# A convolution's prologue in its own layout, and the pass boundaries of a streaming matrix kernel

## What was changed

- Prologue: x is loaded with 4 quadrants of 8 images as 128 partitions (a channel each). Statistics are taken per channel, and a small matmul averages the two channels of a group. The normalised x goes into a padded tile in SBUF, and the 3x3 convolution reads it there as nine taps in 32x32 tiles, 16 at a time, in two halves of the images. The 1x1 convolution reads a flat copy, which is also what is stored to DRAM. f is stored and read back in two halves; the transfers are issued by SyncE.
- Buffers: piece 0 of a slab has places of its own, and the head doesn't use them. So piece 0 of slab 1 is loaded right behind the head, and piece 0 of slab 2 ahead of the end of the head's products. The whole head now waits for both product2 parts of the slab before.
- Pass end: chunks 5 and 6 of the next head are transposed ahead of g; TensorE moves g bank by bank and signals each; the first two updates of f no longer wait for the last banks of g, whose move stands behind the first chunks of the next product1.
- The run of waits ahead of TensorE's first matmul has 256 instead of 142.

```diff
-FILL = [71, 12, 12, 12, 12]
+FILL = [128, 12, 12, 12, 12]
...
-        slab = [slabs[:, i * XS * QUARTER:(i + 1) * XS * QUARTER] for i in range(BUFS)]
+        REST = XS * (QUARTER - BANK)
+        FIRST = XS * BANK
+        rest = [slabs[:, i * REST:(i + 1) * REST] for i in range(BUFS)]
+        first_piece = [slabs[:, BUFS * REST + i * FIRST:BUFS * REST + (i + 1) * FIRST] for i in range(BUFS)]
...
-        def piece_of(b, n, xs=XS):
-
-            return slab[b][:, xs * STARTS[n]:xs * (STARTS[n] + WIDTHS[n])]
+        def piece_of(p, b, n, xs=XS):
+
+            if xs == HEAD_XS:
+
+                at = XS * (STARTS[4] - BANK) if n == 4 else xs * (STARTS[4] if n == 5 else STARTS[n])
+                assert n == 4 or at + xs * WIDTHS[n] <= XS * (STARTS[4] - BANK)
+                return rest[b][:, at:at + xs * WIDTHS[n]]
+            if n == 0:
+                return first_piece[(b - p) % 2]
+            return rest[b][:, XS * (STARTS[n] - BANK):XS * (STARTS[n] + WIDTHS[n] - BANK)]
...
# SyncE, prologue
-            sp.dma_start(x_in_rows, x_in.rearrange("b (g c) h w -> (b g) (c h w)", g=GN_GROUPS)
-                         .rearrange("(t p) c -> p t c", p=P)).then_inc(x_loaded, 16)
-            for n in range(PIECES):
-                load_head(0, n)
+            for k in range(QUADS):
+                sp.dma_start(x_raw[k * C:(k + 1) * C].rearrange("p (i s) -> p i s", s=HW), x_images[k]
+                             ).then_inc(x_loaded, 16)
+            load_head(0, 0)
+            sp.wait_ge(xn_flattened, 1)
+            for k in range(QUADS):
+                sp.dma_start(xn_images[k], xn_flat[k * C:(k + 1) * C].rearrange("p (i s) -> p i s", s=HW)
+                             ).then_inc(xn_stored, 16)
+            for h in range(2):
+                sp.wait_ge(conv_relu, QUADS + 2 * h)
+                if h == 1:
+                    sp.wait_ge(relu_dve, 2)
+                for r in range(QUADS):
+                    sp.dma_start(f_images[r, h], f0_pad[r * C:(r + 1) * C, h::2]).then_inc(f0_stored, 16)
+            sp.wait_ge(f0_stored, 16 * 2 * QUADS)
+            for part in range(2):
+                cols = slice(0, 2 * BANK) if part == 0 else slice(2 * BANK, QUARTER)
+                for q in range(QUADS):
+                    sp.dma_start(f0_rows[q * Q:(q + 1) * Q, cols], f_quarters[q][:, cols]).then_inc(f0_loaded[part], 16)
+            sp.wait_ge(res_done, QUADS)
+            for k in range(QUADS):
+                sp.dma_start(res_images[k], x_raw[k * C:(k + 1) * C].rearrange("p (i s) -> p i s", s=HW)
+                             ).then_inc(res_stored, 16)
+
+            load_piece(1, 0, 1, 0)
             sp.wait_ge(f_ready, 6)
...
# SyncE, passes
                 if p > 0:
-                    load_step(first, lambda n: load_head(b, n))
-                    load_slab(1, first + 1, 1 - b)
-
-                load_slab(2, first + 2, b, split=2)
-                load_slab(3, first + 3, 1 - b)
+                    sp.wait_ge(main_done, first - 1)
+                    sp.wait_ge(last_done, first - 1)
+                    load_head(p, b)
+                    load_piece(1, p, 1 - b, 0)
+
+                    sp.wait_ge(main_done, first)
+                for n in range(1, 4):
+                    load_piece(1, p, 1 - b, n)
+                if p > 0:
+                    sp.wait_ge(last_done, first)
+                for n in range(4, PIECES):
+                    load_piece(1, p, 1 - b, n)
+                if p == 0:
+                    sp.wait_ge(res_stored, 16 * QUADS)
+                load_piece(2, p, b, 0)
+
+                sp.wait_ge(main_done, first + 1)
+                for n in range(1, 3):
+                    load_piece(2, p, b, n)
+                sp.wait_ge(last_done, first + 1)
+                for n in range(3, PIECES):
+                    load_piece(2, p, b, n)
+                load_slab(3, first + 3, p, 1 - b)
...
# VectorE, statistics and normalising
+            dve.wait_ge(x_loaded, 16 * QUADS)
+            for e in range(QUAD_IMAGES):
+                nc.vector.bn_stats(gn[:, e, :], x_raw[:, e * HW:(e + 1) * HW]).then_inc(gn_step, 1)
+            for e in range(QUAD_IMAGES):
+                dve.wait_ge(gn_step, e + 1)
+                nc.vector.bn_aggr(gn_mv[:, e, :], gn[:, e, :]).then_inc(gn_step, 1)
...
+            for h in range(2):
+                for e in range(h, QUAD_IMAGES, 2):
+                    nc.vector.tensor_scalar(xn_inner[:, e], x_raw[:, e * HW:(e + 1) * HW].rearrange("p (h w) -> p h w", w=H),
+                                            gn_pair[:, e, 0:1], gn_sd[:, 4, e:e + 1],
+                                            ALU.subtract, ALU.mult).then_inc(xn_done, 1)
...
# VectorE, pass end
-                turn_after(2, 3, 4)
+                turn_after(2, 3, 4, 5, 6)
                 dve.wait_ge(main_done, last + 1)
                 for q in range(QUADS):
                     nc.vector.transpose(gT[:, q * BANK:(q + 1) * BANK], g_bank[q][:, :]).then_inc(g_turned, 1)
-                turn_after(5)
-                dve.wait_ge(last_done, last + 1)
-                for h in range(2):
-                    nc.vector.transpose(gT_last[:, h * HALVES[0]:(h + 1) * HALVES[0]],
-                                        g_bank[4 + h][:, 0:HALVES[0]]).then_inc(g_turned, 1)
...
-                    dve.wait_ge(g_moved, p * 2 + (2 if n >= 4 else 1))
+                    dve.wait_ge(g_moved, p * 5 + (5 if n >= 4 else n + 1))
...
                 step_f(0)
                 step_f(1)
-                turn_after(6)
+                dve.wait_ge(last_done, last + 1)
+                for h in range(2):
+                    nc.vector.transpose(gT_last[:, h * HALVES[0]:(h + 1) * HALVES[0]],
+                                        g_bank[4 + h][:, 0:HALVES[0]]).then_inc(g_turned, 1)
                 step_f(2)
-                turn_after(7)
                 step_f(3)
 
+                turn_after(7, 8)
                 step_f(4)
-                turn_after(8)
                 step_f(5)
                 turn_after(9)
...
# TensorE, prologue
             fill(0)
...
-            for r in range(CONV_ROUNDS):
-                for kh in range(K):
-                    for k in range(QUADS):
-                        b0 = (k * CONV_ROUNDS + r) * CONV_IMAGES
-                        last = nc.tensor.matmul(banks[r][k * C:(k + 1) * C, :], wff[:, kh, :],
-                                                x_shift[:, b0:b0 + CONV_IMAGES, kh * H:kh * H + HW],
-                                                start=(kh == 0), stop=(kh == K - 1))
+            pe.wait_ge(pair_zeroed, 3)
+            pe.wait_ge(gn_step, 2 * QUAD_IMAGES)
+            nc.tensor.matmul(banks[7][:, 0:QUAD_IMAGES * 2], pair_mean, gn_mv.rearrange("p e v -> p (e v)"),
+                             start=True, stop=True).then_inc(gn_psum, 1)
...
+            for h in range(2):
+                pe.wait_ge(xn_done, QUADS * (h + 1))
+                if h == 1:
+
+                    pe.wait_ge(gn_copied, 1)
+                for t in range(TAPS):
+                    kh, kw = t // K, t % K
+                    for r in range(QUADS):
+                        for k in range(QUADS):
+                            rows = slice(k * C, (k + 1) * C)
+                            last = nc.tensor.matmul(banks[4 * h + k][r * C:(r + 1) * C, 0:HW], w_conv[rows, t, :],
+                                                    padded[rows, 2 * r + h, kh:kh + H, kw:kw + H],
+                                                    start=(t == 0), stop=(t == TAPS - 1))
                 last.then_inc(conv_psum, 1)
...
# TensorE, pass end
-                for q in range(QUADS):
-                    for n in range(4):
+                for n in range(4):
+                    for q in range(QUADS):
                         done = nc.tensor.matmul(g_bank[n][q * Q:(q + 1) * Q, :], fold[n * Q:(n + 1) * Q, :],
                                                 gT[n * Q:(n + 1) * Q, q * BANK:(q + 1) * BANK], start=True, stop=True)
-                done.then_inc(g_moved, 1)
+                    done.then_inc(g_moved, 1)
+
+            def move_last(p):
                 pe.wait_ge(g_turned, p * 6 + 6)
...
             def first_step(p):
                 S, b = p * STEPS, p % 2
                 for n in range(CHUNKS):
+                    if n == 4 and p > 0:
+                        move_last(p - 1)
                     pe.wait_ge(f_ready, p * 6 + (PIECE_OF[n] + 1))
                     product1(S, n, b, HEAD_XS)
```

More of the change, by code:

```diff
@@ L87, in build @@
         e_col = sb("e_col", [P, 4])
[L88 to L111, removed]
+        gn = sb("gn", [P, QUAD_IMAGES, 6])
+        gn_mv = sb("gn_mv", [P, QUAD_IMAGES, 2])
+        gn_pair = sb("gn_pair", [P, QUAD_IMAGES, 2])
+        gn_sd = sb("gn_sd", [P, 5, QUAD_IMAGES])
+        f0_rows = rest[1][:, 0:QUARTER]
+        xn_flat = rest[1][:, QUARTER:QUARTER + QUAD_IMAGES * HW]
```

(128 more changed lines are left out.)

148 lines of the change are left out of this document (51 added, 97 removed).

## What the kernel has to compute

```python
xg = _gn(x)                                   # x: (32, 32, 16, 16), 16 groups of 2 channels
y = relu(conv(xg, Wff, pad=1))                # 32 channels in and out
flat_y = pad(y, 1).reshape(32, 10368)
flat_x = xg.reshape(32, 8192)

def step(fy, _):
    r = flat_x - fy @ W_exp.T
    e = sqrt(sum(r * r))
    grad = -(r / e) @ W_exp
    return (fy - 0.01 * grad, e)

flat_y, _ = scan(step, flat_y, None, length=5)
opt = flat_y.reshape(32, 32, 18, 18)[:, :, 1:-1, 1:-1]
return x + opt + conv(xg, Wbyp, pad=0)
```

## Baseline

| | |
|---|---|
| time, median of 3 runs | 4182.23 us (4179.77 to 4184.98) |
| the profiled execution, time and span | 4180.52 us, 4178.7 us |
| PE busy | 3956.2 us (95%) |
| DVE busy | 3816.6 us (91%) |
| ACT busy | 207.7 us (5%) |
| HBM read, mean rate | 1711.60 MB, 411 GB/s |
| chain that ended last | PE 44%, DMA 41%, DVE 10%, issue 3% |
| one main piece of a slab | 1536 KB, 12.7 us from issue to landing (median) |
| granted TensorE clock, mean | 0.997 |

### One profiled run, no edit

One profiled execution on the slowest core, in us unless ns is written; L12 is line 12 of the kernel. 1 busy time (PEld: TensorE's weight loads), 2 busy tenths in 40 slices (PEclk: granted clock), 3 DMA queues, 4 the chain that ended last, 5 costly groups with the idle time before them and its releaser, 6 DMA issues.

```text
span 4178.7 us, 189148 instructions
## 1 busy us (share of the span) xinstructions
PE 3956.2 (95%) x87698; PEld 2530.2 (61%) x87698; DVE 3816.6 (91%) x2473; ACT 207.7 (5%) x656; POOL 6.5 (0%) x13
## 2 busy tenths in 40 slices
PE   4999999999999999999999999999999999999998
PEld 2666666656666666566666665666666656666665
DVE  5999999989999999899999998999999889999997
ACT  0000000000000000000000000000000000000000
POOL 0000000000000000000000000000000000000000
PEclk9999999999999999999999999999999999999999
DMA  8999999999999999999999999999999999999997
GB/s 276 420 422 423 423 423 422 423 382 420 423 423 423 423 423 423 379 422 423 423 423 423 422 422 375 422 424 422 423 422 423 399 389 422 423 422 423 422 423 298
DMA packets 204538, 1717.56 MB, mean 411 GB/s; under 512 B 24896, under 2 KB 37920, under 8 KB 93984
## 3 DMA queue, kind: packets, MB, share of 16 engines
q1 hardware_dynamic: 186672, 1701.92, 97.6%
q10 hardware_dynamic: 17776, 14.25, 1.4%
HBM read 1711.60 MB, written 4.47 MB: 411 GB/s over the span
## 4 chain that ended last, share of the span: by engine, by line
PE 44%; DMA 41%; DVE 10%; issue 3%; SPq 0%; DVEq 0%; ACT 0%; ACTq 0%; POOL 0%; POOLq 0%
DMA slab<-w_pieces 41%; PE bank L545 33%; DVE wT L384 10%; PE bank L522 9%; PE bank L557 2%; PE bank L533 1%; SPq L201 0%; DVE fT L445 0%; DVEq L380 0%; DVE wT L429 0%; ACT y_sb L323 0%; ACTq L310 0%; DMA slab<-f_scratch 0%; PE bank L495 0%; DVE sT L405 0%
## 5 line engine op out<-in xcount | busy, mean ns | idle before, releaser
L384 DVE STREAM_TRANSPOSE wT<-slab 128x1536 f32<-128x1536 f32 (+2 forms) x2150 | 3671.5, 1755 | 251.6 <-DMA slab<-w_pieces 246.4
L522 PE MATMUL bank<-wT,fT 128*32 128x192 f32 (+1 forms) x34830 | 1618.9, 327 | 122.8 <-DVE wT L384 100.1
L522 PEld LDWEIGHTS bank<-wT,fT 128*32 128x32 f32 x34830 | 1124.9, 110 | 611.9 <-DVE wT L384 228.9
L545 PE MATMUL bank<-slab,sT 32*32 32x512 f32 x40960 | 1420.6, 597 | 13.2 <-issue 9.7
L545 PEld LDWEIGHTS bank<-slab,sT 32*32 32x32 f32 x40960 | 756.1, 103 | 547.9 <-issue 280.2
L557 PE MATMUL bank<-slab,sT 64*64 64x256 f32 (+1 forms) x10240 | 670.0, 394 | 1.4 <-issue 1.2
L557 PEld LDWEIGHTS bank<-slab,sT 64*64 64x64 f32 x10240 | 460.0, 133 | 278.3 <-issue 180.0
L323 ACT ACTIVATE y_sb<-bank 128x192 f32<-128x192 f32 (+1 forms) x215 | 70.9, 330 | 3478.5 <-PE bank L522 3478.5
L533 PE MATMUL bank<-y_sb,fold_to 128*128 128x192 f32 (+1 forms) x860 | 196.3, 351 | 26.4 <-ACT y_sb L323 1.0
L533 PEld LDWEIGHTS bank<-y_sb,fold_to 128*128 128x128 f32 x860 | 133.3, 189 | 106.4 <-ACT y_sb L323 106.3
L405 DVE STREAM_TRANSPOSE sT<-bank 128x384 f32<-128x384 f32 (+1 forms) x215 | 117.6, 547 | 44.5 <-PE bank L533 44.2
(11 more groups left out here) (45 smaller groups left out, 49.5 us busy)
## 6 DMA issues: line engine op xcount, KB each, us to landing
slab<-w_pieces SPq DMA_DIRECT2D x840, 1536.0 KB, 12.7
slab<-w_left SPq DMA_DIRECT2D x210, 864.0 KB, 19.5
slab<-w_right SPq DMA_DIRECT2D x210, 768.0 KB, 20.9
slab<-head_pieces SPq DMA_DIRECT2D x20, 1024.0 KB, 10.4
x_rows<-xn_scratch ACTq DMA_DIRECT2D x210, 24.0 KB, 5.4
slab<-xn_scratch ACTq DMA_DIRECT2D x3, 1024.0 KB, 12.5
slab<-head_left SPq DMA_DIRECT2D x5, 576.0 KB, 13.5
slab<-head_right SPq DMA_DIRECT2D x5, 512.0 KB, 14.3
```

Source lines behind the costliest of these rows:

```text
L384: nc.vector.transpose(to, of).then_inc(t_ready, 1)
L522: done = nc.tensor.matmul(y[k * B:(k + 1) * B], fT[:, block * B:(block + 1) * B], turned[:, i * rows:(i + 1) * rows], start=(0 < block < Q ...
L545: last = nc.tensor.matmul(g_bank[q][n * B:(n + 1) * B, :], sT[rows, at:at + B], piece_of(b, n, xs)[rows, x * BANK:(x + 1) * BANK], start=f ...
```

## A guess before measuring

The prediction took the W_exp transfers to bound the kernel, with the change acting on the holes in that stream. Its terms, 27 + 3.7 + 5 = 35.7 us, took 4182.2 to 4146.5 us, 8 in 10 between 4128 and 4160.

## Measured

The edit saved 0.61% of the run time.

The kernel after takes 4154.62 us (4153.14 to 4156.03, 4 runs) beside 4181.34 us for the kernel before: a ratio of 0.9939, 95% interval 0.9927 to 0.9951, or 26.7 us. The forecast was 4146.5 us with a range of 4128 to 4160.

A forecast was written before the change was run, and what follows sets the result against it.

The forecast's parts named there:

- The stream of W_exp as the bound: Steady state: W_exp transfers bound the kernel, most slices at 420 to 424 GB/s; first, last and pass-boundary ones 375 to 399.
- The prologue: Before the first slab: taps read the normalised tile in place, so f is ready at 44 instead of 70.8, 27 us less.
- The waits ahead of TensorE's first matmul: Start of the prologue: 256 waits named only in the slower case, as eating the prologue's gain; no term in the sum.
- An early first piece: End of the prologue: piece 0 of the first slab comes ahead of f, 1536 KB at 423 GB/s, 3.7 us more.
- The boundaries: Four pass boundaries: early piece 0 only moves the hole; VectorE's saved idle time stays, 1.2 us each, 5 in all.
- The last pass end: End of the last pass: its reordered end gives a few tenths of a us.
- The strongest way to be slower: Later-gated head loads dry the stream 10 us a boundary, and 256 waits eat the prologue's gain: 4195 us; slower, chance 0.02.

## Review

### Why the forecast total held while its terms were off

The kernel became 26.7 us faster (4181.34 to 4154.62 us), where 35.7 were forecast. The main cause is the new prologue, in which the convolution no longer waits for the normalised x to go through DRAM. With it, and the pass boundaries all as before, the kernel took 4162.92 us beside 4180.36, 17.4 us less, and in the trace of the whole change f is ready at 53.64 us for 70.81. Most of the rest, about 9 us, comes from the new order of the loads at the four boundaries, above all the first of a slab's six pieces (piece 0) issued early: with those loads late again the kernel took 4162.60 us.

- **The stream of W_exp as the bound: right.** Steady steps take 18.9 us before and after, at 422 to 423 GB/s. The gain arises in the prologue and within some six steps of a boundary. (The first and last slices of the span, 276 and 298 GB/s, lie below the 375 to 399 that the prediction gives for them.)
- **The prologue, 27 us forecast, 17.2 measured: right in its mechanism, too large.** Dropping the round trip of xn through DRAM works as argued: the convolution starts at 19.69 us for 42.36, where 19 was forecast. The tail from its end to f was taken as about 14 us and measured 14.8. The step that failed is the length of the convolution, estimated at 11 us, to end at 30; it ended at 38.85, 19.2 us after its start. The estimate allowed for a slower TensorE in part of it, but the granted clock was 1.00, its higher level, throughout. Inside a block 128 records take 2.84 us, which makes 12.8 us for the 576 records. What was missing are TensorE's pauses behind blocks of 128 records: 1.61, 0.72 and 1.80 us are listed, and each ends about 2.3 us after a 16 KB transfer of instructions has started. With half the columns in each matmul the convolution still took 16.5 us, and 256 records in its second half 7.9 us for 8.1. So for most of its length the loading of its straight code sets the pace, and not the columns.
- **The code load.** The Trainium skill, page "Runtime: NRT & Kernel Launch", section "Instruction fetch mechanics", says that the program comes in blocks of 16 KiB, 256 instructions, and that the cost of crossing a block is mostly hidden. The trace agrees on the block: instruction transfers of 1.38 MB in 84 packets are 16.4 KB each, and 128 matmul records with their 128 weight loads make 256. It does not agree that the cost is hidden here: with half the columns 1.9 us of matmuls stand beside pauses of about 2. The measurement decides.
- **The waits ahead of TensorE's first matmul: seen as a danger, and priced at nothing in the sum.** The statistics were done at 11.55 us, and the matmul that averages the two channels of a group started at 15.57. Without the waits it started at 11.76, and f was ready 4.9 us sooner, 1.1 of them because the convolution also ran shorter. A table load of ScalarE, 1.28 us ahead of the root, was not in the sum either: the root was forecast for 15.5 and came at about 18. That the convolution still started near its time is luck: the normalising ahead of its first taps took 1.5 us where 3.5 were estimated.
- **An early first piece, 3.7 us forecast, about 0.6 measured.** The time of issue was wrong: the load stands behind the stores of the 1x1 convolution in SyncE's order and was issued at 51.31 us, 2.3 ahead of its fellows. From f to the first transpose of the slab it took 6.8 us, 8.1 before; the kernel was 17.2 us ahead when f was ready and 17.8 ahead at slab 41. With the load right behind the first head the transposes followed f at once, and the trace was 2.1 us further ahead (4151.78 us), though f itself came 1.4 us later, behind a slower convolution.
- **The boundaries, 5 us forecast, 8 to 9 measured, and by the other part: wrong in the mechanism.** The argument was that the early piece only moves the hole in the stream, so that just VectorE's saved idle time, 1.2 us a boundary, would stay. The hole did move, from 82 GB/s at the pass end to 135 GB/s ahead of the third slab's load. But with VectorE's and TensorE's pass end in its old order and the early loads the kernel took 4155.71 us, 1 us more than the kernel after, and with the new pass end and late loads 4162.60, 8 more. So the inference from one window was wrong: that VectorE is busy without a pause for 16.87 us behind the boundary doesn't say that nothing else costs there. The loss lay in the six steps behind it: 455.9 us over the four boundaries before, 447.7 after, against 441.1 at TensorE's undisturbed 18.38 a step. About half of that difference is in pauses of TensorE put down to "issue" (no wait that the profile shows), 10.6 us before and 6.5 after; VectorE's listed waits for pieces of W_exp did not fall, 9.1 before and 11.9 after. How early loads shorten TensorE's pauses stays open. That the transfers of instructions fare better when the stream has its hole later was only argued and isn't shown.
- **The last pass end, a few tenths forecast as a gain: wrong in its sign.** From the last copy of y to the end it took 29.0 us for 28.4, and with the old order 28.4 again.
- **The strongest way to be slower,** head loads gated later that leave the stream dry, was real but small: a stretch of 5 us at 850 falls to 249 GB/s, where the kernel before had 413 at the same point. Its sum doesn't come out either: 10 us at each of four boundaries on top of 4182 make 4222, and the 4195 given keeps the prologue's 27 us, which it says are eaten.

The total came near by luck, because two errors of opposite sign met: some 13 us too much in the prologue and the first piece, about 4 too little at the boundaries.

### What to carry to other kernels

Price a short stretch of many small matmuls by its number of instructions as well as by their columns: 288 matmuls in a row, 576 records in the profile, went for the most part at the pace of their code, about 4 us for 128 records. A load counts from where its queue reaches it, so read what stands ahead of it in the issuing engine's order. And when a hole in a stream moves, compare the whole stretch until the steady state returns, with each part undone, before calling the gain gone.

### What the runs showed of the hardware that I had not expected

Taking away 256 waits ahead of TensorE's first matmul, and nothing else, took the kernel from 4154.62 to 4724.92 us. Transfers of instructions rose from 84 to 498, and in the first pass steps of 18.9 us became 22 and 30 in turn. In the fifth pass, whose loop is code of its own, they stayed at 18.9. The Trainium skill, page "Runtime: NRT & Kernel Launch", section "Instruction fetch mechanics", says that a taken branch to code outside the window that is held forces a load before execution goes on. The 498 transfers agree with that; which places of a loop are good ones, no run here tells. The waits themselves cost at most some 61 ns each, an estimate from 256 of them done by 15.57 us.
